# Mixture-of-experts phase 1 without gathers: first-choice rows scattered in the routing block, second-choice rows scattered during the phase

## Chip, cores and metric

One Trainium2 chip, one NeuronCore. The metric is the device time of one execution of the whole program in microseconds (us); a run's figure is compared as the median of several executions. The engines are named as in the profile: PE (TensorE matmul), PEld (its weight loads), DVE (VectorE), ACT (ScalarE), POOL (GpSimd), SP (SyncE, which here only issues DMAs and waits).

## Reference

A "macaron" block over 16 sequences of 256 tokens with 128 features (4096 tokens): a top-2 mixture of experts, then a delta-rule attention with multiscale convolutions, then the same mixture again. What matters here is the mixture. For each of the two choices k of a token:

```python
eid = top_k_idx[:, k]                         # 8 experts
pos_all = jnp.cumsum(onehot, axis=0) - 1      # rank of the token among those of its expert
pos = take_along_axis(pos_all, eid[:, None], axis=1)[:, 0]
valid = pos < capacity                        # capacity 640
disp = zeros((E, capacity, D)).at[eid, pos_c].add(where(valid[:, None], x_flat, 0.0))
gate = silu(einsum('ecd,efd->ecf', disp, wi_gate))
up = einsum('ecd,efd->ecf', disp, wi_up)      # F = 512
expert_out = einsum('ecf,edf->ecd', gate * up, wo)
out = out + where(valid[:, None], ew[:, None] * expert_out[eid, pos_c], 0.0)
```

So every choice has its own table of 8 x 640 = 5120 slots of one row each, and a token's slot for a choice is known only when all tokens ahead of it have been counted.

## The kernel before

`program` (L2499) runs four blocks, one after the other: `route` (L345), `experts` for the first mixture ("e1", phase 1, with `raw` given), `attention` (which also routes the second mixture), and `experts` for the second mixture ("e2", phase 2, `raw` is None). Each block has one instruction stream for each engine; semaphores order the work between engines, and the engines meet at a block's end.

**route.** The 32 tiles of 128 tokens are worked in 4 groups of 8 (GRP). DVE takes the statistics of a group (`statistics`), ranks its logits (`rank`), makes one-hot rows (`one_hot`), keeps running counts (`tally`), and turns the positions that PE counts into slots (`assign`, L467, whose last instruction L478 writes `k.slot`). ACT normalises the rows into `k.xn`. `k.slot[:, j, 0]` is the slot of choice 0 for tile j, `[:, j, 1]` that of choice 1. Then, for the gathers of phase 1, the slots of choice 0 are inverted: DVE's `mark` (L480, with L310 to L322) and PE's `list_spots` (L605) after each group, and, after the last, DVE's L530 and L531 write `k.inv`, the row of `io.table` that belongs in each slot. SP writes the normalised rows as they are into `io.table` (`keep_rows`, L394). POOL scatters the choice-1 rows of the first 22 tiles (EARLY) into `io.queue` (`scatter`, L280: one indirect DMA for each tile of 128 rows, x 131 floats), then waits for `indexed`, and gathers the first three 128-row tiles of expert 0 (`pick_rows`, L302; `gather`, L292, shown in the trace under L294). PE fills idle time with throw-away matmuls (`keep_clock`, L670).

**experts.** 16 steps q: the 8 experts with choice 0, then the 8 with choice 1. In a step 640 rows (5 tiles) come into `xs[q % 4]`, PE transposes them (`turn`, L856; transposes at L866; tiles 0 to 2 are part 0, tiles 3 and 4 part 1), ACT and DVE split them into a high and a low part (L925, L961), and 8 `gate_up` units of six matmuls each (L894 to L896) run, each followed by silu on ACT (L939) and a product on DVE (L998), which raises `hidden` by one. The down projection of step q-1 (`down`, L872) is interleaved with the units of step q. The transposes of step q+1 stand after unit 1 of step q (after unit 5 in step 0).

In phase 1, POOL's stream (L1038 to L1062) sets where rows come from. Choice 0: POOL gathers each 128-row tile from `io.table` by `k.inv` (`pick`, 5 DMAs a step, 40 in all with those of the routing block), and between them it sends the remaining 10 choice-1 scatters (SENT_WITH) and works through `raw.folding` (L182), a generator of 70 pieces of elementwise work that prepares the attention's weights; one `next(folding)` is one piece. After step 7's gathers it works off the rest of the folding. Choice 1: SP waits until all 32 choice-1 scatters have landed (L796), then loads 640 rows of `io.queue` with one plain DMA a step (`load_rows`, L793). SP's stream is in program order (L836 to L848): in iteration q it loads the gate weights of q+2, the rows of q+2, the down weights of q+1, stores step q-1 and clears a table.

Phase 2 has another way for choice 0: `attention` scatters the rows to their slots with `line_up` (L286, trace L288) into `io.line`; SP waits for all 32 of them (L827), loads step 0 in two parts and later steps with plain DMAs; PE runs 50 `keep_clock` matmuls at the start.

Each scatter needs its table cleared first, as unfilled slots must hold zeros (`clear`, L685); in the routing block SP clears `io.queue` (L405).

Of the kernel before, what the change touches and what calls it, by code (L numbers as in the profile page):

```python
# [29 lines left out]
P = 128  # L30
# [49 lines left out]
NL = SLOTS // P  # L80
S_LANE, S_BASE, S_ROW, S_TILE = 0, P, P + NL, P + NL + 1
S_END = S_TILE + NT
CLEARS = 2
ROUND = 1.5 * 2.0 ** 30
EARLY = 22


def shape_constants():

    c = np.zeros((P, C_END), np.float32)  # L90
    p = np.arange(P)
    c[:, C_ID:C_ID + P] = np.eye(P)
    c[:, C_HEAD:C_HEAD + H] = p[:, None] // DH == np.arange(H)[None, :]
    e = np.arange(CHUNK)
    c[:, C_NEG:C_NEG + CHUNK] = -1.0 * (e[None, :] < p[:, None] % CHUNK)
    c[:, C_INC:C_INC + CHUNK] = p[:, None] % CHUNK <= e[None, :]
    c[:, C_IOTA:C_IOTA + E] = np.arange(E)
    c[:, C_TOKEN:C_TOKEN + NT] = p[:, None] + P * np.arange(NT)[None, :] - APART
    c[:, C_TRASH:C_END] = NTOK + p[:, None] + P * np.arange(2 * CT)[None, :]
    return c  # L100


def spot_constants():

    c = np.zeros((P, S_END), np.float32)
    c[:, S_LANE:S_LANE + P] = np.arange(P)
    c[:, S_BASE:S_BASE + NL] = P * (np.arange(NL) - NL)
    c[:, S_ROW] = np.arange(P) + 1
    c[:, S_TILE:S_END] = P * np.arange(NT)
    return c  # L110
# [174 lines left out]

def line_up(pool, k, io, j):  # L286
# [8 lines left out]


def table_rows(table, g):

    return table[1 + g * GRP * P:1 + (g + 1) * GRP * P, :].rearrange("(n p) d -> p n d", p=P)


def pick_rows(pool, table, k, q, dst, begin, end, got):  # L302

    for s in range(begin, end):
        gather(pool, table, k.inv[:, q * CT + s:q * CT + s + 1], dst[:, s, :], got[s] if q % E == 0 else got)


def find_spots(dve, link, place, base, lane):

    link(dve.tensor_scalar(base, place, -(P - 1) / 2.0, ROUND, ALU.add, ALU.add))  # L310
    link(dve.tensor_scalar(base, base, -ROUND, None, ALU.add))
    link(dve.tensor_tensor(lane, place, base, ALU.subtract))


def mark_spots(dve, link, k, g, base, lane, by_lane, by_base, spots, marked):

    dve.tensor_tensor(by_lane, bc(k.spots[:, S_LANE:S_LANE + P].unsqueeze(1), [P, GRP, P]),
                      bc(lane.unsqueeze(2), [P, GRP, P]), ALU.is_equal)
    link(dve.tensor_tensor(by_base, bc(k.spots[:, S_BASE:S_BASE + NL].unsqueeze(1), [P, GRP, NL]),
                           bc(base.unsqueeze(2), [P, GRP, NL]), ALU.is_equal))  # L320
    dve.tensor_scalar(spots[:, :, 0, :], by_base, k.spots[:, S_ROW:S_ROW + 1], None, ALU.mult)
    dve.tensor_tensor(spots[:, :, 1, :], by_base,  # L322
                      bc(k.spots[:, S_TILE + g * GRP:S_TILE + (g + 1) * GRP].unsqueeze(2), [P, GRP, NL]),
                      ALU.mult).then_inc(marked, 1)
# [20 lines left out]
def route(nc, io, keep, raw):  # L345
# [5 lines left out]
    with ExitStack() as ctx:  # L351
# [15 lines left out]
        base, lane, found = sb("base", [P, GRP]), sb("lane", [P, GRP]), sb("found", [P, NL])  # L367
        by_lane, by_base = sb("by_lane", [P, GRP, P], BF16), sb("by_base", [P, GRP, NL], BF16)
        spots = sb("spots", [P, GRP, 2, NL], BF16)
# [7 lines left out]
        sgot, later = sem("sgot"), sem("later")  # L377
# [4 lines left out]
        mgot, based, warmed, indexed = sem("mgot"), sem("based"), sem("warmed"), sem("indexed")  # L382
        marked, listed = sem("marked"), sem("listed")
# [7 lines left out]
        def _(sp):  # L391
            x = io.x.rearrange("(n p) d -> p n d", p=P)

            def keep_rows(g):  # L394
                sp.wait_ge(normed, g + 1)
                sp.dma_start(table_rows(io.table, g), k.xn[:, own(g), :]).then_inc(k.tabled, 16)

# [7 lines left out]
            clear(sp, io.queue, CLEARS, raw.blank, cleared)  # L405
            sp.dma_start(k.spots[:], io.spots).then_inc(sgot, 16)
# [15 lines left out]
        def _(dve):  # L422
# [57 lines left out]
            def mark(g):  # L480
                if not g:
                    dve.wait_ge(sgot, 16)
                find_spots(dve, link, place[:, own(g), 0], base[:], lane[:])
                behind(dve, listed, g)
                mark_spots(dve, link, k, g, base[:], lane[:], by_lane[:], by_base[:], spots[:], marked)

# [27 lines left out]
            mark(0)  # L514
# [3 lines left out]
            mark(1)  # L518
# [4 lines left out]
            mark(2)  # L523
# [52 lines left out]
        def _(pe):  # L576
# [28 lines left out]
            def list_spots(g):  # L605
                pe.wait_ge(marked, g + 1)
                for j in range(GRP):
                    at = g * GRP + j
                    mm = pe.matmul(plist[:, 0:2 * NL], by_lane[:, j, :], spots[:, j, :, :].rearrange("p t a -> p (t a)"),
                                   start=(at == 0), stop=(at == NT - 1))  # L610
                mm.then_inc(listed, 1)

# [18 lines left out]
            list_spots(0)  # L631
# [3 lines left out]
            list_spots(1)  # L635
            count(2)
            keep_clock(pe, k, pidle, 12)
            list_spots(2)
            count(3)
            keep_clock(pe, k, pidle, 10)  # L640
            list_spots(3)
# [5 lines left out]
        def _(pool):  # L647
# [5 lines left out]
            for j in range(EARLY):  # L653
# [8 lines left out]
        return range(chain.num, listed.num + 1)  # L662
# [34 lines left out]
def experts(nc, io, keep, name, raw=None, spent=None):  # L697
# [7 lines left out]
    with ExitStack() as ctx:  # L705
# [4 lines left out]
        width = ROW if raw else WIDE  # L710
# [14 lines left out]
        picked = k.picked  # L725
# [6 lines left out]
        first = k.first if raw else [sem(f"opened{i}") for i in range(2)]  # L732
# [13 lines left out]
        LINED = E if raw else 1  # L746
        SENT_WITH = (0, 0, 0, 0, 2, 2, 3, 3)
# [6 lines left out]
        def picked_in(buffer, end):  # L754
            return len([p for p in range(1, end) if p % NX == buffer])

        def rows_got(q):
            if q >= LINED:
                return 16 * ((q - LINED) // NX + 1)
            return 16 * CT * picked_in(q % NX, q + 1)  # L760
# [31 lines left out]
        def _(sp):  # L792
            def load_rows(q):  # L793
# [4 lines left out]
                if not c:  # L798
                    sp.dma_start(rows_of(q), io.line[e * CAP:(e + 1) * CAP, :].rearrange(
# [1761 lines left out]
```

## Time and profile before

| what | value |
|---|---|
| median of 3 runs | 975.02 us (970.53 to 977.16) |
| profiled execution, its own time | 973.15 us |
| span of the profiled execution | 971.4 us |
| granted TensorE clock, mean of the span | 0.938 |
| busy: PE, PEld, DVE, ACT, POOL | 861.1, 755.1, 551.1, 384.7, 482.0 us |
| PE instructions / POOL instructions | 11862 / 589 |

The span is what the trace shows from the first instruction to the last; 1.75 us of the profiled execution lie around it. A busy PE is not PE at its peak: at half the granted clock a matmul is twice as long and still busy. POOL's rows for indirect DMAs show the time in which it writes the descriptors, not the transfer; the time "to landing" of the table of DMA issues runs from issue to the arrival.

### The profile page before, as it was taken

The page shows a single profiled execution, that of the slowest core. Times are in us where ns is not written, and L with a number is a line of the kernel's source. Part 1 is how long each engine was busy: PE and PEld are TensorE (multiplying, and loading weights), DVE is VectorE, ACT ScalarE, POOL GpSimd, SP SyncE. Part 2 cuts the span into 40 slices and gives each one's busy share as a digit, 9 for nine tenths or more (in the row PEclk, how much of TensorE's full clock was granted, in tenths as well). Part 3 has the DMA queues.
Part 4 walks back from the last instruction along what each step waited for, and adds up shares of the span by engine and source line. Part 5 has one row for each costly group of instructions (what it writes and reads, how often), then busy time and mean ns, then how long its engine had stood idle before and what let it go on. Part 6 is the DMA issues. An engine that isn't in the chain of part 4 may idle for free. (4 is left out here: it accounts for less than half of the span.)

```text
span 971.4 us, 28139 instructions
## 1 busy us (share of the span) xinstructions
PE 861.1 (89%) x11862; PEld 755.1 (78%) x11862; DVE 551.1 (57%) x1680; ACT 384.7 (40%) x790; POOL 482.0 (50%) x589
## 2 busy tenths in 40 slices
PE   8579969999948879998899879988987899999996
PEld 6469969999936657786667657776765699999996
DVE  6845536555445854658385834474456366666662
ACT  5334424444215332365246523561252344444441
POOL 2779998255620002482228712883244444445667
PEclk9689979999978798999999999996978799999999
DMA  9843864442140110012001120011111634435544
GB/s 311 142 126 100 270 223 158 135 127 91 50 128 1 23 28 21 4 23 53 17 4 32 37 79 25 24 37 44 40 37 61 204 115 145 137 121 118 122 86 45
DMA packets 75466, 86.09 MB, mean 89 GB/s; under 512 B 9751, under 2 KB 62147, under 8 KB 74316
## 3 DMA queue, kind: packets, MB, share of 16 engines
q1 hardware_dynamic: 61132, 63.74, 22.1%
q0 software_dynamic: 14208, 20.55, 9.1%
q8 instruction: 94, 1.54, 0.7%
q14 instruction: 32, 0.26, 0.1%
HBM read 46.70 MB, written 34.01 MB: 83 GB/s over the span
## 5 line engine op out<-in xcount | busy, mean ns | idle before, releaser
L998 DVE TENSOR_TENSOR e_hid<-e_sg,e_pu 128x320 f32<-128x320 f32 x256 | 124.8, 488 | 172.5 <-ACT e_sg L939 154.7
L939 ACT ACTIVATE e_sg<-e_pg 128x320 f32<-128x320 f32 x256 | 112.0, 438 | 210.3 <-PE e_pg L896 210.2
L282 POOL DMA_INDIRECT queue<-wide_rows,slot x64 | 66.9, 1045 | 68.0 <-DVE slot L478 16.6
L894 PE MATMUL e_pg<-e_xlo,e_whi 128*128 128x320 f32 x256 | 96.7, 378 | 0.8 <-DVE e_xlo L961 0.8
L882 PE MATMUL e_po<-e_expert,e_hid 128*128 128x128 f32 x640 | 84.4, 276 | 1.3 <-DVE e_hid L998 1.3
L882 PE MATMUL e_po<-expert,e_hid 128*128 128x128 f32 x640 | 84.2, 274 | 0.0
L882 PEld LDWEIGHTS e_po<-e_expert,e_hid 128*128 128x128 f32 x640 | 80.6, 193 | 1.8 <-DVE e_hid L998 1.8
L882 PEld LDWEIGHTS e_po<-expert,e_hid 128*128 128x128 f32 x640 | 80.3, 191 | 0.1
L895 PE MATMUL e_pg<-e_xhi,e_wlo 128*128 128x320 f32 x256 | 79.8, 312 | 0.0
L896 PE MATMUL e_pu<-e_xhi,e_whi 128*128 128x320 f32 x256 | 79.8, 312 | 0.0
L895 PE MATMUL e_pu<-e_xhi,e_wlo 128*128 128x320 f32 x256 | 79.7, 311 | 0.0
L896 PE MATMUL e_pg<-e_xhi,e_whi 128*128 128x320 f32 x256 | 79.5, 311 | 0.0
L894 PE MATMUL e_pu<-e_xlo,e_whi 128*128 128x320 f32 x256 | 79.2, 309 | 0.0
L1089 POOL TENSOR_TENSOR first_rows<-a_inv,a_nmat 128x31 f32<-128x31 f32 (+15 forms) x93 | 49.8, 535 | 58.3 <-DVE a_nmat L1871 51.8
L329 POOL DMA_INDIRECT out<-e_rows,e_token x40 | 61.8, 1546 | 30.6 <-DVE e_rows L977 17.0
L288 POOL DMA_INDIRECT line<-wide_rows,slot x32 | 32.5, 1014 | 74.1 <-PE a_po L1520 51.6
L335 POOL DMA_INDIRECT out<-e_rows,e_token x40 | 38.9, 972 | 56.5 <-DVE e_rows L974 39.0
L341 POOL DMA_INDIRECT token<-e_rows,e_token x40 | 39.4, 984 | 47.0 <-DVE e_rows L972 40.2
L1091 POOL TENSOR_TENSOR a_inv<-a_inv,first_rows 128x31 f32<-128x31 f32 (+15 forms) x93 | 56.2, 604 | 7.3
L294 POOL DMA_INDIRECT expert<-rows,slot x16 | 15.4, 964 | 89.2 <-issue 46.5
L1408 PE MATMUL a_pz<-a_vhi,lag_hi 128*128 128x512 f32 x128 | 56.2, 439 | 2.2 <-DVE a_vlo L1819 2.2
L1408 PE MATMUL a_pz<-a_vlo,lag_hi 128*128 128x512 f32 x128 | 53.5, 418 | 0.0
(351 smaller groups left out, 2142.4 us busy)
## 6 DMA issues: line engine op xcount, KB each, us to landing
expert<-wexp_in SPq DMA_DIRECT2D x14, 512.0 KB, 4.2
e_expert<-wexp_in SPq DMA_DIRECT2D x14, 512.0 KB, 4.2
line<-blank SPq DMA_DIRECT2D x3, 1310.0 KB, 6.4
e_xs<-queue SPq DMA_DIRECT2D x12, 327.5 KB, 4.7
e_xs<-line SPq DMA_DIRECT2D x6, 647.5 KB, 6.0
expert<-wexp_in SPq DMA_DIRECT2D x14, 256.0 KB, 2.7
e_expert<-wexp_in SPq DMA_DIRECT2D x14, 256.0 KB, 2.7
queue<-blank SPq DMA_DIRECT2D x2, 1310.0 KB, 9.6
```

The source lines that it names most:

```text
L282: pool.indirect_dma_start(io.queue, bass.IndirectOffsetOnAxis(ap=k.slot[:, j, 1:2], axis=0), k.xn[:, j, :], None, bounds_check=SLOTS - 1, ...
L329: pool.indirect_dma_start(io.out, bass.IndirectOffsetOnAxis(ap=token, axis=0), src, None, bounds_check=NTOK + SPARE - 1, oob_is_err=True, ...
L341: pool.indirect_dma_start(io.token, bass.IndirectOffsetOnAxis(ap=token, axis=0), src, None, bounds_check=NTOK - 1, oob_is_err=False).then_ ...
L882: mm = pe.matmul(down_bank(tile), hid[par][:, f, s * P:s * P + P], w[par][:, 2, f * P:f * P + P], start=(f == 0), stop=(f == FT - 1))
L894: pe.matmul(out, whi[par][:, i, fs], xlo[par][:, cols], start=True, stop=False)
L895: pe.matmul(out, wlo[par][:, i, fs], xhi[par][:, cols], start=False, stop=False)
L896: pe.matmul(out, whi[par][:, i, fs], xhi[par][:, cols], start=False, stop=True).then_inc(gued, 1)
L939: act.activation(sg[n % 2][:], pg[n % 2][:, 0:HALF], ACT.Silu).then_inc(silued, 1)
L998: dve.tensor_tensor(hid[q % 2][:, f, c * HALF:c * HALF + HALF], sg[n % 2][:], pu[n % 2][:, 0:HALF], ALU.mult).then_inc(hidden, 1)
L1089: link(eng.tensor_tensor(part, bc(inv[:, j:j + 1, 0:j + 1], shape), bc(factor, shape), ALU.mult))
L1091: link(eng.tensor_tensor(rest, rest, part, ALU.add))
L1408: mm = pe.matmul(pz[:, bank, :].rearrange("p (s l) -> p s l", s=SEQS), w[:, kind + lag, :], x[:, :, start:start + P], start=first, stop=last)
```

## The change

Choice 0 of phase 1 gets the layout of phase 2. A new table `io.front` of 5120 rows takes the choice-0 rows; POOL scatters all 32 tiles into it in the routing block (`front`), in the place of the 22 choice-1 scatters and three gathers; the block clears `io.front` first and `io.queue` later. SP waits for all 32 (`k.fronted`) at the start of phase 1, then loads all rows plainly. The inversion (`mark`, `list_spots`, `k.inv`), `io.table` and its writes, and all 40 gathers go. The 32 choice-1 scatters are sent by POOL in the first half of phase 1: scatter j waits until `hidden` has reached 3j/2+1, and two pieces of the folding follow each. Phase 1 also starts with 50 `keep_clock` matmuls, as phase 2 does.

```diff
+def front(pool, k, io, j):
+    pool.indirect_dma_start(io.front, bass.IndirectOffsetOnAxis(ap=k.slot[:, j, 0:1], axis=0),
+                            k.xn[:, j, :], None, bounds_check=SLOTS - 1, oob_is_err=False).then_inc(k.fronted, 16)
...
@@ route, sync
-            clear(sp, io.queue, CLEARS, raw.blank, cleared)
-            sp.dma_start(k.spots[:], io.spots).then_inc(sgot, 16)
+            clear(sp, io.front, CLEARS, raw.blank, cleared)
...
-            sp.dma_start(io.table[0:1, :], raw.blank[0:1, 0:ROW]).then_inc(k.tabled, 16)
-            keep_rows(0)
-            keep_rows(1)
-            keep_rows(2)
-            keep_rows(3)
+            clear(sp, io.queue, CLEARS, raw.blank, k.emptied)
...
@@ route, vector
-            mark(0)
             factor(3)
             assign(1)
             rank(2)
-            mark(1)
             one_hot(2)
             tally(2)
             assign(2)
             rank(3)
-            mark(2)
             one_hot(3)
...
             assign(3)
-            mark(3)
-            dve.wait_ge(listed, NGRP)
-            link(dve.tensor_copy(found[:], plist[:, 0:NL]))
-            dve.tensor_tensor(k.inv[:], found[:], plist[:, NL:2 * NL], ALU.add).then_inc(indexed, 1)
...
@@ route, tensor
-            list_spots(0)
...
@@ route, gpsimd
-            for j in range(EARLY):
+            for j in range(NT):
                 if j % GRP == 0:
                     pool.wait_ge(normed, j // GRP + 1)
                     pool.wait_ge(slotted, j // GRP + 1)
-                scatter(pool, k, io, j, k.queued[0])
-            pool.wait_ge(indexed, 1)
-            pool.wait_ge(k.tabled, 16 * (NGRP + 1))
-            pick_rows(pool, io.table, k, 0, first_rows(k, ROW), 0, OPEN_TILES, k.first)
+                front(pool, k, io, j)
...
@@ experts, sync
-            if raw:
-                sp.wait_ge(first[CT - 1], 16)
-            else:
-                sp.wait_ge(k.lined, 16 * NT)
-                for part, begin, end in ((0, 0, OPEN_TILES), (1, OPEN_TILES, CT)):
-                    sp.dma_start(rows_of(0)[:, begin:end, :], io.line[begin * P:end * P, :].rearrange(
-                        "(s p) d -> p s d", p=P)).then_inc(first[part], 16)
-                load_rows(1)
+            sp.wait_ge(k.fronted if raw else k.lined, 16 * NT)
+            for part, begin, end in ((0, 0, OPEN_TILES), (1, OPEN_TILES, CT)):
+                sp.dma_start(rows_of(0)[:, begin:end, :], lines[begin * P:end * P, :].rearrange(
+                    "(s p) d -> p s d", p=P)).then_inc(opened[part], 16)
+            load_rows(1)
             sp.dma_start(w[1][:].rearrange("p a b -> p (a b)"), io.wexp[P:2 * P, :]).then_inc(wgot[1], 16)
-            if not raw:
-                load_rows(2)
-                load_rows(3)
+            load_rows(2)
+            load_rows(3)
             for q in range(NQ):
                 if q + 2 < NQ:
                     load_gates(q + 2)
-                if max(LINED, NX) <= q + 2 < NQ:
+                if NX <= q + 2 < NQ:
                     load_rows(q + 2)
...
@@ experts, tensor
-            if not raw:
-                keep_clock(pe, k, pu[1], 50)
+            keep_clock(pe, k, pu[1], 50)
             turn(0, 0)
...
@@ experts, gpsimd
                 folding = raw.folding(pool, k, folded)
-                for q in range(3):
-                    pick(q)
-                sent = EARLY
-                for q in range(3, E):
-                    rows_read(pool, q - NX)
-                    for n in range(CT):
-                        pick_rows(pool, io.table, k, q, rows_of(q), n, n + 1, picked[q % NX])
-                        next(folding)
-                    for _ in range(SENT_WITH[q]):
-                        send(sent, sent + 1)
-                        sent += 1
-                        next(folding)
-                assert sent == NT
+                pool.wait_ge(k.emptied, 16 * CLEARS)
+                for j in range(NT):
+                    pool.wait_ge(hidden, 3 * j // 2 + 1)
+                    send(j, j + 1)
+                    next(folding)
+                    next(folding)
                 for _ in folding:
                     pass
                 pool.wait_ge(queued, 16 * NT)
```

## Rows read from the trace of the kernel before

**Rows 1.** Windows by stage: busy us of each engine, granted clock, DMA share, GB/s.
```profile
20.00:54.00 34.00, 21.17 (x153) 16.18 (x153) 27.72 (x154) 11.09 (x27) 25.61 (x25) 0.70 0.78 148
54.00:155.00 101.00, 88.04 (x640) 86.03 (x638) 50.27 (x119) 39.91 (x91) 90.39 (x127) 0.93 0.56 173
155.00:262.00 107.00, 107.00 (x831) 106.69 (x831) 60.50 (x156) 44.16 (x102) 57.65 (x63) 1.00 0.40 123
```

**Rows 2.** What PE waited for from 54 to 300 us: total, times, longest.
```profile
PE e_pt L866 <- DMA e_xs<-table,inverse: 11.8, 3, 8.4
```

**Rows 3.** Timeline of POOL, routing block: start, length; first and last of 22 scatters.
```profile
20.45 1.15 POOL L282 DMA_INDIRECT queue<-wide_rows,slot  x1 [16.59 <-DVE slot L478]
...
48.55 1.00 POOL L282 DMA_INDIRECT queue<-wide_rows,slot  x1 [0.30 <-issue]
```

**Rows 4.** Timeline of DVE, routing block: last slots, and the inverted list.
```profile
45.49 0.17 DVE L478 TENSOR_SCALAR slot<-r_place 128x16 uint32<-128x16 f32 x1
...
49.50 0.20 DVE L531 TENSOR_TENSOR inverse<-r_found,r_plist 128x40 uint32<-128x40 f32 x1
```

**Rows 5.** Timeline of POOL: end of the attention's scatters, phase 2's first scatter.
```profile
757.37 0.97 POOL L288 DMA_INDIRECT line<-wide_rows,slot  x1 [0.30 <-issue]
758.64 0.98 POOL L288 DMA_INDIRECT line<-wide_rows,slot  x1 [0.30 <-issue]
771.20 0.97 POOL L282 DMA_INDIRECT queue<-wide_rows,slot  x1 [11.58 <-DVE e_hid L998]
```

**Rows 6.** Timeline of PE in phase 2, start to the transposes of step 8.
```profile
753.01 7.17 PE L674 MATMUL e_pu<-const 128*128 128x256 bf16 x50 [2.40 <-PEq L1110]
764.44 0.47 PE L866 MATMUL e_pt<-const,first_rows 128*128 128x128 f32 x1 [4.26 <-DMA first_rows<-line]
...
767.88 0.61 PE L894 MATMUL e_pg<-e_xlo,e_whi 128*128 128x320 f32 x1
...
851.52 0.71 PE L866 MATMUL e_pt<-const,first_rows 128*128 128x128 f32 x5
```

**Rows 7.** DMA issues: count, KB each, median us to landing.
```profile
expert<-wexp_in SPq DMA_DIRECT2D x14, 256.0 KB, 2.7
first_rows<-queue SPq DMA_DIRECT2D x4, 327.5 KB, 4.1
queue<-wide_rows,slot POOLq DMA_INDIRECT x64, 2.5
first_rows<-line SPq DMA_DIRECT2D x1, 388.5 KB, 3.2
```

**Rows 8.** Timeline of PE in phase 1: first matmul, transposes of steps 5 to 8.
```profile
56.70 0.38 PE L894 MATMUL e_pg<-e_xlo,e_whi 128*128 128x320 f32 x1 [0.50 <-DVE e_xlo L961]
...
108.44 0.71 PE L866 MATMUL e_pt<-const,e_xs 128*128 128x128 f32 x5
...
120.49 0.71 PE L866 MATMUL e_pt<-const,e_xs 128*128 128x128 f32 x5
...
141.12 1.33 PE L866 MATMUL e_pt<-const,e_xs 128*128 128x128 f32 x5 [8.40 <-DMA e_xs<-table,inverse]
...
155.13 0.71 PE L866 MATMUL e_pt<-const,first_rows 128*128 128x128 f32 x5
```

**Rows 9.** Timeline of POOL in phase 1: first piece of the folding, last pieces.
```profile
70.67 1.01 POOL L189 TENSOR_TENSOR wtap<-taps,wqkv 128x384 f32<-128x384 f32 x1
...
157.64 3.12 POOL L252 CAST lag_hi<-full 128x384 fp32r<-128x384 f32 x6
160.84 6.09 POOL L259 TENSOR_TENSOR lag_lo<-full,lag_hi 128x384 fp32r<-128x384 f32 x6
```

**Rows 10.** Groups by line, POOL's indirect DMAs from 70.6 to 167 us: busy, mean ns, idle before.
```profile
L294 POOL DMA_INDIRECT e_xs<-table,inverse x19 | 18.9, 997 | 3.1 <-issue 3.1
L282 POOL DMA_INDIRECT queue<-wide_rows,slot x10 | 10.3, 1031 | 1.7 <-issue 1.7
L294 POOL DMA_INDIRECT first_rows<-table,inverse x5 | 5.2, 1042 | 0.8 <-issue 0.8
```

More of the change, by code:

```diff
@@ L294, in gather @@
     pool.indirect_dma_start(dst, None, table, bass.IndirectOffsetOnAxis(ap=index, axis=0)).then_inc(got, 16)
[L297 to L324, printed above, removed]
 def add_up(pool, io, token, src, stored):
@@ L376, in route @@
         xgot, cleared, cgot, wiped = [sem(f"xgot{i}") for i in range(NGRP)], sem("cleared"), sem("cgot"), sem("wiped")
-        sgot, later = sem("sgot"), sem("later")
+        later = sem("later")
         summed, centred = sem("summed"), sem("centred")
@@ L478, in assign @@
                 dve.tensor_scalar(k.slot[:, own(g), :], place[:, own(g), :], float(SLOTS), None, ALU.add).then_inc(slotted, 1)
[L480 to L485, printed above, removed]
             dve.memset(warm[:], 0.0).then_inc(warmed, 1)
@@ L603, in count @@
                           start=False, stop=True).then_inc(placed, 1)
[L605 to L611, printed above, removed]
             pe.wait_ge(warmed, 1)
@@ L656, in _ @@
                     pool.wait_ge(slotted, j // GRP + 1)
[L657 to L662 removed]
+                front(pool, k, io, j)
+        return range(chain.num, warmed.num + 1)
 def first_rows(k, width):
@@ L731, in experts @@
         stored = [[sem(f"stored{i}") for i in range(NR)], k.delivered] if raw else k.stored
-        first = k.first if raw else [sem(f"opened{i}") for i in range(2)]
+        opened = [sem(f"opened{i}") for i in range(2)]
         FIRST_PART = OPEN_TILES * P
@@ L752, in rows_of @@
             return xs[q % NX]
-        def picked_in(buffer, end):
-            return len([p for p in range(1, end) if p % NX == buffer])
         def rows_got(q):
-            if q >= LINED:
-                return 16 * ((q - LINED) // NX + 1)
-            return 16 * CT * picked_in(q % NX, q + 1)
+            return 16 * ((q - 1) // NX + 1)
         def stores(q):
@@ L856, in turn @@
             def turn(q, part):
-                if q >= LINED:
-                    pe.wait_ge(xgot[q % NX], rows_got(q))
-                elif q:
-                    pe.wait_ge(picked[q % NX], rows_got(q))
+                pe.wait_ge(xgot[q % NX] if q else opened[part], rows_got(q) if q else 16)
                 behind(pe, xsplit, 2 * q - 1 + part if q else 0)
                 for s in range(OPEN_TILES if part else 0, CT if part else OPEN_TILES):
-                    if not q and (raw or s in (0, OPEN_TILES)):
-                        pe.wait_ge(first[s if raw else part], 16)
                     at = s % OPEN_TILES * P
@@ L1014, in _ @@
         def _(pool):
-            def pick(q):
-                rows_read(pool, q - NX)
-                pick_rows(pool, io.table, k, q, rows_of(q), 0 if q else OPEN_TILES, CT, picked[q % NX] if q else first)
             def send(begin, end):
@@ L1072, in _ @@
                 all_stored(pool, c)
-        return range(wgot[0].num, (stored[0][NR - 1] if raw else indexed).num + 1)
+        return range(wgot[0].num, opened[1].num + 1)
 def behind(eng, sem, value):
@@ L2458, in __init__ @@
         self.xn, self.x = self.wide[:, :, 0:ROW], self.wide[:, :, ROW:WIDE]
-        self.written, self.tabled = m.sem("written"), m.sem("tabled")
+        self.written, self.emptied, self.fronted = m.sem("written"), m.sem("emptied"), m.sem("fronted")
         self.queued = [m.sem(f"queued{i}") for i in range(2)]
@@ L2462, in __init__ @@
         self.stored = [[m.sem(f"stored{c}{i}") for i in range(4)] for c in range(TOPK)]
-        self.picked = [m.sem(f"picked{i}") for i in range(NX)]
         self.fetched = m.sem("fetched")
@@ L2466, in __init__ @@
         self.first_rows = m.sb("first_rows", [P, CT * WIDE])
-        self.first = [m.sem(f"first{s}") for s in range(CT)]
-        self.spots, self.inv = m.sb("spots", [P, S_END]), m.sb("inverse", [P, NL], U32)
         self.w = m.sb("expert0", [P, 3, F])
@@ L2491, in __init__ @@
         self.out = nc.dram_tensor("out", (NTOK + SPARE, D), F32, kind="ExternalOutput").ap()
-        self.spots = given("spots")
         self.queue, self.line = scratch("queue", SLOTS, ROW), scratch("line", SLOTS, WIDE)
-        self.table = scratch("table", NTOK + 1, ROW)
+        self.front = scratch("front", SLOTS, ROW)
         self.rows = scratch("rows", SLOTS + 1, D)
```

34 lines of the change are left out of this document (4 added, 30 removed).

## Prediction

> **What bounds the kernel now.** I read the trace in this order: windows by stage, PE's waits, then the timelines of PE and POOL in the stages that the diff touches. From 155 to 262 us PE is busy all of 107 us at a granted clock of 1.00: that stage has nothing to give [rows 1]. From 54 to 155, the half of phase 1 that still gathers, PE is busy 88.04 of 101 us, while POOL is at 90.39 [rows 1]. PE's waits say why: 11.8 us in three waits for gathered rows, 8.4 of them in one [rows 2]. That one ends at 141.12, at the transposes for step 7; without it they would have stood at 132.7 [rows 8]. So POOL, which gathers, scatters and folds weights in one stream, sets the end of this half. An undisturbed step is 120.49 - 108.44 = 12.05 us [rows 8]. The step from 141.12 to 155.13 took 14.01 with no wait in it: after the long wait the same five transposes take 1.33 us instead of 0.71, that is TensorE's lower level (1.2 GHz instead of 2.4), and it costs 14.01 - 12.05 = 1.96 us [rows 8]. In the routing block the last slots stand at 45.66 and the inverted list at 49.70 [rows 4]; the first real matmul of phase 1 is at 56.70 [rows 8].
>
> The change moves three things on this path: when phase 1 starts, the gather waits inside it, and the time at which choice 1's rows are complete. I call the time of phase 1's first matmul S, and follow it to the transposes for step 8 (155.13 before), the first that need all 32 choice-1 scatters. Behind them both kernels do the same work on a busy PE, so the shift there is the shift of the end.
>
> **1. Start of phase 1, S.** Before, 22 scatters start from 20.45 to 48.55, one per (48.55 - 20.45)/21 = 1.338 us; only the first waits for slots, the others follow 0.30 us behind the one ahead [rows 3]. So POOL's own pace sets them, not the routing arithmetic. Now 32 must go ahead of phase 1, each of the same 128 rows of 131 floats. Ten more at 1.338 put the start of the 32nd at 48.55 + 13.4 = 61.9. Removing the four `mark` steps and the inversion brings the last slots forward on DVE, but POOL takes tiles 24 to 31 only after 20.45 + 24 x 1.338 = 52.6, and the slots were there at 45.66 even before: this saving is worth nothing. The inversion's tail (45.66 to 49.70) goes too, and POOL's pace is what is late next. At the best pace of the trace, 758.64 - 757.37 = 1.27 at the end of the attention [rows 5], all 31 gaps would put the 32nd at 59.8.
>
> From the last scatter's start to the first matmul phase 2 shows the same sequence (landing, SP's wait, load of three tiles, transposes, splits): 758.64 to 767.88, 9.24 us [rows 5, 6]. Phase 1's rows are narrower (131 floats against 259), 197 KB for three tiles against 388.5 KB; that load took 3.2, a 256 KB one 2.7 [rows 7], so I take off 0.6 (between 0 and 1.0). S = 61.9 + 9.24 - 0.6 = 70.6, which is 13.9 later than 56.70. Its bounds are 59.8 + 8.2 = 68.0 and 61.9 + 9.24 = 71.2, or 11.3 to 14.5 later.
>
> The 50 new `keep_clock` matmuls cost 7.17 us in phase 2 and ended 4.26 us before the data [rows 6]; I cost them at nothing under the same cover. The rival below removes that cover.
>
> The Trainium skill, SBUF — State Buffer, section "Who interferes with whom", says that DVE in its two-port modes and GpSimd lock each other out of a shared port pair, so that GpSimd can't write descriptors meanwhile. By that rule the gap between 1.338 and 1.27 is DVE's, the removed `mark` work gives it back, and the start comes 2.1 us earlier: 984 instead of 986 us on the profiled execution's footing. The two paces agree with it as far as they go.
>
> **2. From S to the transposes for step 8, without a wait.** Before: 155.13 - 56.70 = 98.43 [rows 8], with 11.8 us of gather waits and the slow stretches behind them. With plain loads phase 2 does the same eight steps in 851.52 - 767.88 = 83.64 [rows 6], its slow start included. Gain: 14.8 us. All the gather waits are in it. SP's row loads for steps 1 to 7 are queued as in phase 2, so I expect none of them late.
>
> **3. The choice-1 scatters.** They are the new risk, since all 32 now stand in phase 1, with two folding pieces behind each, in POOL's order. What POOL needs: before, from the first piece at 70.67 to the end of the last at 160.84 + 6.09 = 166.93 it was never idle for long, 96.26 us, with all 70 pieces and 34 indirect DMAs [rows 9, 10]. The DMAs took 34.4 busy and 5.6 idle, 40.0 us or 1.18 each [rows 10]. So the folding is 56.3 us; its last 8 pieces are two of L252 (a third of 3.12) and L259's 6.09, 7.1 together [rows 9]; the first 62 take 49.2. Up to the start of the 32nd scatter POOL does 31 scatters and these 62 pieces: 31 x 1.18 + 49.2 = 85.7 us. The first starts 771.20 - 767.88 = 3.3 behind the first matmul, as in phase 2 where it also waits for `hidden` [rows 5, 6]. The pacing by `hidden` asks for 3 units in two scatters, 1.5 eighths of a 12.05 us step, 2.26 us each; POOL needs 85.7/31 = 2.76. So POOL lags its pacing throughout and sets the time: 32nd scatter at S + 89.0, landed 2.5 later, step 8's rows loaded 4.1 later [rows 7]: S + 95.6. PE is there at S + 83.64. A wait of 12.0 us takes the place of the 8.4 us one. The old wait ended with the last gathers; here it ends with the last scatter.
>
> Bounds: with the routing block's pace (1.338 instead of 1.18) 4.9 more, with a 2.7 us load 1.4 less: 10.6 to 16.9. While SP waits for the scatters, the down weights of step 7, the store of step 5, a table clear and the gate weights of step 9 queue behind it. They are needed in steps 8 and 9, so I cost this at nothing; if PE did not wait anyway, it would be bounded by one load, 2.7 us [rows 7].
>
> **4. After the wait** PE is at its lower clock for a while, as after the 8.4 us wait: 1.96 us more, 0 to 2.0. Before, that loss lay ahead of 155.13 and is in the 98.43.
>
> **5. What costs nothing.** The clear of `io.queue` stays two DMAs on SP and moves behind the weight loads, in the place of four table writes; POOL needs it only at S + 3.3. The table of constants, PE's `list_spots` and `io.table` go beside POOL's scatters. From step 8 on POOL has 57.65 us of work in 107 [rows 1], and the rest of the folding (7.1 us) stands far ahead of the first delivery.
>
> **Sum.** 13.9 - 14.8 + 12.0 + 2.0 = +13.1 us. The profiled execution, 973.15 with 1.75 around its span, becomes 986.2; it was 1.9 below the median of the runs, on which the same sum gives 988.1. I predict 987. The bounds give 11.3 - 14.8 + 10.6 + 0 = +7.1 to 14.5 - 14.8 + 16.9 + 2.0 = +18.6, so 980 to 993.
>
> **Rivals.**
> - *Not slower: the scatters keep up.* If POOL follows the pacing, the 32nd goes at unit 47, within step 5, and the rows of step 8 are there in time. Then terms 3 and 4 are 0, and -0.9 is left: 972 to 974, no change. It decides at (83.64 - 3.3 - 6.6)/31 = 2.38 us for one scatter and two pieces. For it: a pacing is written in, and 15 of the pieces are short. Against it: 2.76 from rows that include all pieces under the same load. Chance 0.13.
> - *Later start: the blocks meet only when POOL's last scatter is done.* Then PE's 50 matmuls begin at 62.9, end at 70.1, and with 767.88 - 764.44 = 3.4 [rows 6] S is 73.5: +16 in all, 989; with those matmuls all at half clock, at most another 7.2 us. For it: PE runs dry in the routing block some 20 us ahead of POOL. Against: in phase 2 these matmuls began at 753.01, when five of the last scatters were still to run, the last at 758.64 [rows 5, 6]. Chance 0.14.
> - *Faster scatters in the routing block, by the port rule above:* -2.1, 984. Its mechanism is POOL's spacing at 1.27 instead of 1.338. Chance 0.06.
> - *The change doesn't do what it says:* gathers remain, or a row load comes late in each step; nothing in the diff speaks for it. 0.03, on either side.
>
> **Numbers.** Forecast 0.64. About 1% is what a measurement of this kernel can tell from no change, 9.8 us or 984.8. Three quarters of the forecast's own range lie above it: 0.48, with 0.14 of the later start and 0.03 of the rest 0.65 slower. The scatters that keep up, a quarter of the forecast and most of the rest give 0.31 for within 1%; 0.04 is left for faster. The range reaches down to 976, leaving most of the keeping-up case out, and up to 995.
>
> **What would show it.** The profile after should show 32 scatters at some 1.3 us without gaps from 20.45 to about 62; PE's first expert matmul near 70.6; no PE wait in steps 1 to 6; POOL without idle time from S + 3 until the folding ends; one wait of about 12 us at the transposes for step 8, put down to the load of `queue` rows, ending near 166; 107 us of steady PE behind it. I am wrong if the wait is under 5 us (POOL's pace), or if S is under 65 (the scatters' pace).

## Result and profile after

Over ten executions each, the kernel after took 994.6 us at the median (991.8 to 1000.6), the kernel before 977.7 (970.5 to 982.0). The ratio is 1.0187, 95% interval 1.0156 to 1.0219: about 18 us slower. Forecast were 13.1 us on the profiled execution's footing, 987.0 us in all. The direction came as forecast, and up to the attention the places lie within 1 to 4 us of the forecast ones; some 5 us more are lost further back, in a stage whose code the diff does not touch. The profiled execution of the kernel after took 994.64 us (span 992.7, granted clock 0.923). Its span grew by 21.3 us, more than the +7.1 to +18.6 to which the prediction's bounds added up.

The rows follow the steps of the prediction. In the code after, L768 are the transposes (L866 before), L796 the first expert matmul (L894), L593 `keep_clock` (L674), L273 the new scatter of choice 0 and L267 that of choice 1 (L282).

Timeline of POOL after: first and last scatter of choice 0 in the routing block, first and last of choice 1 in phase 1 (start, length, idle time before it and what ended that).

```profile
20.73 1.15 POOL L273 DMA_INDIRECT front<-wide_rows,slot  x1 [16.87 <-DVE slot L426]
...
61.01 0.97 POOL L273 DMA_INDIRECT front<-wide_rows,slot  x1 [0.30 <-issue]
72.73 0.97 POOL L267 DMA_INDIRECT queue<-wide_rows,slot  x1 [10.76 <-DVE e_hid L899]
...
161.04 0.98 POOL L267 DMA_INDIRECT queue<-wide_rows,slot  x1 [0.17 <-issue]
```

Where 22 scatters stood in [rows 3], 32 stand one behind the other, only the first waiting for slots, the others 0.30 us behind the one ahead: (61.01 - 20.73)/31 = 1.30 us each. In phase 1 the last of the 32 scatters goes at 161.04, again without a wait worth the name: POOL's own pace, (161.04 - 72.73)/31 = 2.85 us for a scatter and its two pieces, sets it.

Timeline of PE after: the throw-away matmuls at the start of phase 1, its first real work, and the transposes for step 8 and step 9.

```profile
46.43 7.60 PE L593 MATMUL e_pu<-const 128*128 128x256 bf16 x50 [6.77 <-PEq L312]
...
66.02 0.47 PE L768 MATMUL e_pt<-const,first_rows 128*128 128x128 f32 x1 [11.99 <-DMA first_rows<-front]
...
69.47 0.61 PE L796 MATMUL e_pg<-e_xlo,e_whi 128*128 128x320 f32 x1
...
166.56 1.32 PE L768 MATMUL e_pt<-const,first_rows 128*128 128x128 f32 x5 [9.89 <-DMA first_rows<-queue]
...
180.25 0.71 PE L768 MATMUL e_pt<-const,e_xs 128*128 128x128 f32 x5
```

S, the first matmul, is at 69.47 (56.70 in [rows 8]), forecast 70.6. The transposes for step 8 waited 9.89 us and stand at 166.56, forecast a wait of 12.0 and 166.2. They take 1.32 us where the row after them takes 0.71: TensorE came out of the wait at its lower level (1.2 instead of 2.4 GHz), and the step took 180.25 - 166.56 = 13.69 us instead of the 12.05 of an undisturbed one.

What PE waited for after, from 40 to 300 us (total, times, longest).

```profile
PE e_pt L768 <- DMA first_rows<-front: 12.0, 1, 12.0
...
PE e_pt L768 <- DMA first_rows<-queue: 9.9, 1, 9.9
...
PE e_pg L796 <- DVE e_xlo L862: 1.9, 1, 1.9
```

The 11.8 us of gathered rows in [rows 2] are gone; one wait for the plain load of choice 1 stands in their place. The last line is a wait in step 1 that the prediction did not have. Ahead of the split of the rows (`e_xlo`) DVE split weights (`e_wlo`, L854): one such instruction took 2.73 us while POOL worked on two pieces of the folding, where it took 0.69 us at the same place of phase 2, without the folding.

Timeline of SP after: the load of step 8's rows, and the attention's first load of the table of tokens.

```profile
163.36 0.37 SPq L713 DMA_DIRECT2D first_rows<-queue  x1
...
288.64 0.38 SPq L1093 DMA_DIRECT2D expert<-token  x1
```

The same row before:

```profile
275.55 0.38 SPq L1203 DMA_DIRECT2D expert<-token  x1
```

So the attention begins 288.64 - 275.55 = 13.09 us later, where the sum gave +13.1 for the end. That they agree to 0.1 us is luck: errors of 1 to 4 us cancelled (below), and in a second execution of the kernel before the same load stood 2.3 us later. The instructions of the two programs are the same from here on. But the last scatter onto `line` stands at 758.64 before [rows 5] and 21.4 us later after:

```profile
780.02 0.97 POOL L279 DMA_INDIRECT line<-wide_rows,slot  x1 [0.30 <-issue]
```

From there to the end of the span it is 971.4 - 758.64 = 212.8 us before and 992.7 - 780.02 = 212.7 after. So 8.3 us were lost in the attention of these two executions.

Windows after, by stage as in [rows 1], and the attention from its first load to its last scatter (stretch, length, busy us and instructions of PE, PEld, DVE, ACT, POOL, granted clock, DMA share, GB/s).

```profile
20.00:54.00 34.00, 23.14 (x159) 18.44 (x157) 17.52 (x130) 12.01 (x29) 25.66 (x26) 0.70 0.47 161
54.00:155.00 101.00, 86.80 (x632) 84.91 (x632) 52.76 (x115) 38.67 (x87) 82.49 (x118) 0.92 0.58 185
155.00:262.00 107.00, 97.11 (x739) 96.53 (x738) 55.75 (x144) 41.31 (x95) 50.36 (x55) 0.95 0.40 123
...
288.64:780.02 491.38, 431.17 (x8575) 337.69 (x8576) 281.62 (x840) 195.50 (x358) 187.41 (x269) 0.91 0.13 36
```

The attention before:

```profile
275.55:758.64 483.09, 423.47 (x8575) 330.99 (x8576) 281.13 (x840) 195.61 (x358) 186.45 (x269) 0.93 0.13 36
```

The same 8575 matmuls take 7.7 of the 8.3 us more, DVE, ACT and POOL within 1 us what they took. What grew is the duration of matmuls, and the granted clock fell from 0.93 to 0.91. At two levels, a clock c over a time T means 2 x (1 - c) x T at the lower one: 68 us before, 88 us after.

What PE waits for by name did not grow in sum: it is idle 59.6 us before and 60.2 after, and the part of this in which it stands still with no releaser in the table of waits ("issue") went from 14.0 to 17.4 us. The largest such line from 255 to 800 us, after and before (L1370 and L1480 are the same line of code):

```profile
PE a_po L1370 <- issue: 4.9, 3, 2.8
```

```profile
PE a_po L1480 <- issue: 4.5, 6, 1.6
```

The longest went from 1.6 to 2.8 us. In PE's timeline, after, it stands here; before, PE stood still for 0.40 us in the same group of 128 matmuls:

```profile
472.88 0.24 PE L1370 MATMUL a_po<-a_nmat,a_kn 32*32 32x32 f32 x2 [2.81 <-issue]
```

```profile
453.49 1.15 PE L1480 MATMUL a_po<-a_nmat,a_kn 32*32 32x32 f32 x112 [0.40 <-issue]
```

The table of DMA queues has the cause, after:

```profile
q8 instruction: 94, 1.54, 0.6%
```

94 packets carry 1.54 MB of instructions, 16.4 KB each. That is 256 instructions of 64 bytes, the size and number that the Trainium skill gives in "Runtime: NRT & Kernel Launch", section "Instruction fetch mechanics"; it calls the crossing of a block "mostly hidden". From 40 to 300 us that agrees with the trace, where PE has no stall of this kind; in the attention the measured stalls say otherwise. There the 256 instructions of a block, 128 pairs of a weight load and a matmul, are worked off in some 3.6 us where it is densest, and the trace has the time of each transfer: the one ahead of the 2.81 us stall ran from 470.43 to 471.59, and PE went on at 472.88. In the twelve profiles of this text the attention has 204 such stalls, and each of them ends 1.2 to 1.6 us behind the end of a transfer of this queue. So PE stands still where its instructions come late. Ahead of the attention the change takes 32 `list_spots` matmuls from PE's stream and adds 50 `keep_clock` ones: 18 more, so each block ends at another instruction of the attention.

### The profile page after: what moved, and what is told of

Its sections match the earlier page's. It is cut to its first block and busy times, and to the rows that moved or that the text cites. A ratio compares the mean times of both kernels' runs of the same rounds, so it can differ in the third digit from the quotient of the medians.

```text
span 992.7 us, 28172 instructions
## 1 busy us (share of the span) xinstructions
PE 872.5 (88%) x11880; PEld 765.5 (77%) x11880; DVE 543.9 (55%) x1650; ACT 384.6 (39%) x790; POOL 476.5 (48%) x581
## 3 DMA queue, kind: packets, MB, share of 16 engines
q8 instruction: 94, 1.54, 0.6%
## 5 line engine op out<-in xcount | busy, mean ns | idle before, releaser
L796 PE MATMUL e_pg<-e_xlo,e_whi 128*128 128x320 f32 x256 | 96.8, 378 | 2.5 <-DVE e_xlo L862 2.3
L267 POOL DMA_INDIRECT queue<-wide_rows,slot x64 | 67.7, 1058 | 58.9 <-DVE e_hid L899 23.4
L796 PE MATMUL e_pu<-e_xlo,e_whi 128*128 128x320 f32 x256 | 79.3, 310 | 0.0
L1298 PE MATMUL a_pz<-a_vhi,lag_hi 128*128 128x512 f32 x128 | 58.3, 455 | 4.7 <-DVE a_vlo L1709 4.7
```

What stands on the lines that cost most here:

```text
L267: pool.indirect_dma_start(io.queue, bass.IndirectOffsetOnAxis(ap=k.slot[:, j, 1:2], axis=0), k.xn[:, j, :], None, bounds_check=SLOTS - 1, ...
L796: pe.matmul(out, whi[par][:, i, fs], xlo[par][:, cols], start=True, stop=False)
L1298: mm = pe.matmul(pz[:, bank, :].rearrange("p (s l) -> p s l", s=SEQS), w[:, kind + lag, :], x[:, :, start:start + P], start=first, stop=last)
```

## Experiments

There were two questions: does POOL's pace, and nothing else in the change, make the 13 us, and what lengthens the attention? For the second there were three theories: tiles that moved to other addresses with the removed ones, POOL's folding, and the length of PE's instruction stream.

**One piece of folding behind each scatter** (`one_piece`), the kernel after with

```diff
                     next(folding)
-                    next(folding)
```

> The changed kernel with one piece of the folding behind each of the 32 choice-1 scatters instead of two. Theory (POOL's order makes the 9.89 us wait at step 8): a scatter and one piece need about 1.97 us, less than the pacing's 2.26, so the 32nd scatter goes with unit 47, some 68 us behind the first matmul, the rows of step 8 land near 145 us, and PE does not wait at 156.7: the wait of 9.89 and the 1.64 us of lower clock behind it go, and the end of phase 1 (SP's first load of the token table, at 288.64 after the change, 275.55 before) comes near 277. Rival (the wait is the scatters' landing or SP's queue, not POOL's order): the wait stays above 5 us and that load above 284.

Measured 978.7 us (975.2 to 986.8), ratio 1.0028 (1.0001 to 1.0056). Its waits of PE from 60 to 300 us have no wait for step 8:

```profile
PE e_pt L768 <- DMA first_rows<-front: 12.2, 1, 12.2
...
PE e_pt L768 <- DMA e_xs<-front: 0.7, 1, 0.7
```

and the transposes of step 8 stand in PE's timeline at

```profile
156.09 0.71 PE L768 MATMUL e_pt<-const,first_rows 128*128 128x128 f32 x5
```

In this execution phase 1 began at 71.77, so step 8 came 84.3 us behind it, where the prediction's second term has 83.64. The wait is made by the folding between the scatters. The ratios differ by about 1.6%: 9.9 us of wait, 1.6 of lower clock behind it, and 2.9 on the way from S to step 8 (87.2 us in the kernel after). Yet its attention still took 490.4 us: neither the wait nor the spread of the folding lengthens it.

**The removed tiles kept as padding** (`pad`), the kernel after with

```diff
+        self.spots, self.inv = m.sb("spots", [P, 201]), m.sb("inverse", [P, 40], U32)
```

> The changed kernel with the two kept tiles that it removed (804 and 160 bytes a partition) allocated again and unused, so that every tile of the attention and of phase 2 lies where it lay before. Up to the attention the same as the changed kernel. Theory A (TensorE's granted clock falls at other places of the attention, whatever the addresses): the attention, from SP's first load of the token table to the start of the last line scatter, lasts anything between 480 and 494 us (before 483.1, changed 491.4), and the ratio stays within 1.010 to 1.025. Theory B (addresses): it lasts 483 within 1, and the ratio falls to 1.013.

Measured 995.1 us, ratio 1.0207 (1.0159 to 1.0255), attention 489.5 us: the addresses of the tiles are not it.

**The kernel before once more** (`before_again`), unchanged.

> The kernel before, unchanged, for a second look at the attention. Theory A (the granted clock falls at places that differ from one execution to the next): the attention lasts 480 to 494 us, and not 483.1 again; the routing block and phase 1 repeat within 0.5 us. Theory B (addresses or code): 483 within 1.

Measured 972.85 us, attention 481.3 us, so the 483.1 above was no single case, though 481.3 lies outside "483 within 1" too. Phase 1 did not repeat within 0.5 us: SP's first load of the token table stood at 277.82 instead of 275.55. So single profiles of one kernel differ by some 2 us at such places.

**Fewer pieces between the gathers** (`fewer_pieces`), the kernel before with 10 pieces in steps 3 to 7 instead of 25:

```diff
-                        next(folding)
+                        if n in (0, 3):
+                            next(folding)
```

> The kernel before with 10 instead of 25 pieces of the folding between the gathers of steps 3 to 7 (behind gathers 0 and 3 of a step instead of each); the others run behind the last scatter. Theory (POOL's order of work, not the gathers as such, makes the 8.4 us wait at step 7): 15 pieces of some 0.8 us less ahead of step 7's gathers, so the wait falls from 8.40 to under 1 us, the 1.96 us of lower clock behind it go as well, and SP's first load of the token table comes about 10 us earlier, near 265; ratio about 0.989, if the attention takes as long as before. Rival (the gathers bound it by themselves, 5 a step with their landing): the wait stays above 4 us.

Measured 964.8 us (960.4 to 967.3), ratio 0.9879 (0.9826 to 0.9932): faster than both kernels. Its waits of PE from 40 to 300 us show what is left of the 11.8 us of [rows 2], and its timeline the transposes of step 8, at 155.13 in [rows 8]:

```profile
PE e_pt L866 <- DMA e_xs<-table,inverse: 4.2, 2, 2.6
```

```profile
144.16 0.71 PE L866 MATMUL e_pt<-const,first_rows 128*128 128x128 f32 x5
```

The expectation of less than 1 us at step 7 held; the 4.2 us stand at the first steps, where the gathers are close behind the start. So the gathers were not the trouble of the kernel before: the folding ahead of them in POOL's stream was, and 10.97 us come back by moving it, without another layout.

**The stream as long as before** (`same_length`), the kernel after with

```diff
-            keep_clock(pe, k, pu[1], 50)
+            keep_clock(pe, k, pu[1], 32 if raw else 50)
```

> The changed kernel with 32 instead of 50 of the throw-away matmuls at the start of phase 1, so that PE's instruction stream is as long ahead of the attention as in the kernel before (the change took 32 matmuls of the inversion out and put 50 in: 18 more). Theory C (PE's instructions come in blocks, and PE stalls where a block is late; 18 matmuls more move these places in the attention to ones with a longer stall, behind which TensorE's clock falls): the attention lasts 481 to 486 us as in the three profiles of the kernels with the old length (483.1, 481.3, 486.1), the waits put down to issue have none over 2 us, and the ratio falls from 1.019 to about 1.013 (the 13.1 us of the blocks ahead). Theory A (clock at random places): the attention stays at 489 to 492 or scatters, the ratio stays at 1.019.

Measured 988.3 us, ratio 1.0131 (1.0097 to 1.0166). Phase 1 began at 69.06 and waited 10.0 us at step 8 as in the kernel after, and no stall was over 1.8 us, as expected; the attention, 486.5 us, just missed the expected 481 to 486. By the two ratios, each against the kernel before as timed beside it, 18 throw-away matmuls at the start, under a wait of 12 us, cost some 5.5 us far behind them (0.56%, with an interval of 0.47 to either side).

**The kernel before with 18 matmuls more** (`before_longer`):

```diff
-            keep_clock(pe, k, pidle, 6)
+            keep_clock(pe, k, pidle, 15)
...
-            keep_clock(pe, k, pidle, 12)
+            keep_clock(pe, k, pidle, 21)
```

> The kernel before with 18 more throw-away matmuls in the routing block, where PE idles 3.7 and 3.9 us (9 ahead of the second count, 9 ahead of the third group's list). Theory C: the attention takes the changed kernel's length, 488 to 492 us, with a wait put down to issue of some 2.8 us at the state products, and the ratio is 1.005 to 1.008, though nothing of the change is in it; routing block and phase 1 end within 1 us of before. Theory A or a cause in the change itself: 481 to 486 and a ratio of 1.000.

Measured 982.4 us, ratio 1.0078 (1.0047 to 1.0110), attention 488.4 us. SP's first load of the token table came at 277.71, 2.2 us later than in the first profile of the kernel before and as in the second. Its stalls from 255 to 800 us have the row of the kernel after, at the same line under its older number:

```profile
PE a_po L1480 <- issue: 4.9, 5, 2.8
```

**One piece, and the stream as long as before** (`one_piece_same`): both edits.

> The changed kernel with one piece of the folding behind each scatter and 32 throw-away matmuls. Theory C and POOL's order together: no wait at step 8, SP's first load of the token table near 276.5 as with one piece alone, the attention 481 to 486; ratio 0.996 to 1.000 (one piece alone gave 1.0028). If C is wrong: 1.003 again.

Measured 970.5 us, ratio 0.9981 (0.9955 to 1.0007), against 1.0028 with the longer stream; attention 478.8 us against 490.4, even shorter than expected.

**Only 24 scatters of choice 0** (`fronts24`). It leaves the choice-0 rows of the last eight tiles out.

```diff
-            for j in range(NT):
+            for j in range(24):
...
-            sp.wait_ge(k.fronted if raw else k.lined, 16 * NT)
+            sp.wait_ge(k.fronted if raw else k.lined, 16 * (24 if raw else NT))
```

> The changed kernel with only the first 24 tiles scattered into the front table, and SP waiting for 24: it leaves the choice-0 rows of the last 8 tiles out. Theory (POOL's pace of 1.28 us a scatter sets the start of phase 1, not the slots): first matmul of phase 1 at 69.47 - 8 x 1.276 = 59.3, within 0.7; PE's wait for the rows falls from 12.0 to about 2. Rival (the block's end, the slots or the load set it): later than 62.

Measured 990.6 us, once. Its scatters, in POOL's timeline, and PE's timeline from the throw-away matmuls to the first real one:

```profile
23.05 1.15 POOL L273 DMA_INDIRECT front<-wide_rows,slot  x1 [19.20 <-issue]
...
52.62 0.97 POOL L273 DMA_INDIRECT front<-wide_rows,slot  x1 [0.30 <-issue]
```

```profile
41.21 5.62 PE L593 MATMUL e_pu<-const 128*128 128x256 bf16 x50 [0.50 <-PEq L312]
57.58 0.47 PE L768 MATMUL e_pt<-const,first_rows 128*128 128x128 f32 x1 [10.76 <-DMA first_rows<-front]
...
61.02 0.60 PE L796 MATMUL e_pg<-e_xlo,e_whi 128*128 128x320 f32 x1
```

The time of the start was missed: this execution's first scatter was 2.3 us later than in the kernel after. The distances hold: (52.62 - 23.05)/23 = 1.29 us a scatter, and 61.02 - 52.62 = 8.40 us from the last to the first matmul, against 69.47 - 61.01 = 8.46. POOL's scatters set S. PE's wait stayed at 10.8 us, as the throw-away matmuls too began 5.2 us earlier.

**A longer stream still** (`one_block` with 160 matmuls, 128 more than before; `half_block` with 96, 64 more than before). If only the places of the blocks' ends counted, 128 pairs, one block, should give them back.

```diff
-            keep_clock(pe, k, pu[1], 50)
+            keep_clock(pe, k, pu[1], 160 if raw else 50)
```

> Edit: the kernel after, with 160 keep_clock matmuls in place of 50 while the routing is made, so that TensorE's stream ahead of the attention has 128 bf16 matmuls more than the kernel before's. One transfer of instructions carries 16.4 KB, which is 128 pairs of a weight load and a matmul, if each of the two takes 64 bytes: the attention then meets the ends of these transfers at the places of the kernel before again. Theory (places of the late transfers): the attention is back at 478 to 487 us, the last scatter onto line at 766 to 776 us, ratio 1.010 to 1.015; the start moves by 0 to 1 us, since 160 matmuls end near 67 us and the first data arrive at 66. Rival (a shorter stream ahead of the attention is simply faster, whatever its place): the attention takes 489 to 496 us, ratio 1.019 or more.

> Edit: the kernel after, with 96 keep_clock matmuls in place of 50, so that TensorE's stream ahead of the attention has 64 bf16 matmuls more than the kernel before's, half of what one transfer of instructions carries. Theory (places of the late transfers): the stalls that the profile shows as issue stand at other places in the attention than in either kernel, and its length is between 478 and 496 us; the theory can't say where. Rival (a shorter stream is simply faster): the attention takes 489 to 496 us, ratio 1.019 or a little more, and no less than with 50 matmuls.

`one_block` took 988.2 us, ratio 1.0118 (1.0053 to 1.0182), and `half_block` 989.9 us, ratio 1.0140 (1.0085 to 1.0194). Phase 1 of `one_block` began at 70.47, 1.0 later than after, and its transposes of step 8 stood at 166.36. Both attentions are shorter than that of the kernel after, against the rival that a shorter stream is simply faster; of the ratios only that of `one_block` excludes the rival's 1.019. With 487.75 us `one_block` misses the forecast 478 to 487 by a little, its ratio lies within the forecast, and the place of the last scatter, 775.94, too. What the theory says of the places holds: counted from the program's end, all 19 stalls of the attention in `one_block` stand within one matmul of a place where a kernel with no matmul more has one, none of the 85 in the kernels with 18 more does, and none of the 13 in `half_block`.

The attention of all profiled executions, from the first load of `token` to the last scatter onto `line`, its longest stall, and a part of it picked around the 2.81 us stall above: 1400 matmuls, the same in each kernel (469.35 to 523.42 in the kernel after, 453.91 to 504.64 before).

| kernel | matmuls ahead, against before | attention us | granted clock | longest stall us | the 1400 matmuls, us | of these at the lower clock |
|---|---|---|---|---|---|---|
| one_piece_same | +0 | 478.8 | 0.94 | 1.8 | 50.5 | 0.0 |
| before_again | +0 | 481.3 | 0.94 | 1.7 | 49.9 | 0.0 |
| before | +0 | 483.1 | 0.93 | 1.6 | 50.7 | 0.0 |
| fewer_pieces | +0 | 486.1 | 0.94 | 1.7 | 50.2 | 0.0 |
| same_length | +0 | 486.5 | 0.92 | 1.8 | 50.1 | 0.0 |
| half_block | +64 | 487.2 | 0.92 | 2.2 | 48.4 | 0.0 |
| one_block | +128 | 487.8 | 0.92 | 1.6 | 49.9 | 0.0 |
| before_longer | +18 | 488.4 | 0.92 | 2.8 | 55.8 | 7.6 |
| pad | +18 | 489.5 | 0.92 | 2.5 | 53.2 | 3.4 |
| one_piece | +18 | 490.4 | 0.90 | 2.8 | 54.9 | 6.4 |
| after | +18 | 491.4 | 0.91 | 2.8 | 54.1 | 5.3 |
| fronts24 | +18 | 496.2 | 0.91 | 3.1 | 54.8 | 6.8 |

All five with 18 matmuls more are longer than all others. Whole attentions scatter by several us, so the weight lies on the timed pairs and on these 1400 matmuls: there the five take 53.2 to 55.8 us and the other seven 48.4 to 50.7. Each of the five has its stall of 2.5 to 3.1 us at L1370 there, and the clock falls in the five alone: during this stall in one, and within 0.9 us of its end in the others (in the kernel after at 473.77).

## Why the prediction was wrong

**Start, S.** +13.9 forecast, +12.8 found. POOL's pace was 1.30 us instead of 1.338, and the way from the last scatter's start to the first matmul 8.46 instead of 8.64 us. The mechanism held, as `fronts24` shows. Without the `mark` work the prediction's rival had 1.27 us; the trace went half of the way, 0.04 us a scatter or 1.2 us over the 31 gaps, and the difference lies in single scatters (the longest 1.61 us before, 1.47 after; most take 0.97 in both). The rule of the Trainium skill, SBUF — State Buffer, section "Who interferes with whom", agrees with the direction, but the trace does not show which DVE instruction, if any, held these few up.

**S to step 8 without a wait.** 83.64 us forecast. In `one_piece`, where the wait is gone, it is 84.3. In the kernel after PE reached the place 166.56 - 9.89 - 69.47 = 87.2 us behind S, 1.9 us of the 3.6 too many in the wait for `e_xlo` shown above, most of the rest by a lower clock behind it (0.84 and 0.96 in the two steps from 75.84 to 96.25, where phase 2 has 1.00). Phase 2, the model, has no folding on POOL beside these steps; "no PE wait in steps 1 to 6" failed.

**The new wait.** 12.0 us forecast, 9.9 found, below the lower bound of 10.6, as PE came 3.6 us later and the last scatter at S + 91.6 instead of S + 89.0. That POOL falls behind its pacing held: with one piece less behind each scatter it does not, and the wait goes. This was the decision between the forecast and the rival of the scatters that keep up, and it fell as forecast.

**Lower clock behind the wait.** 1.96 us forecast, 13.69 - 12.05 = 1.64 found.

**The sum up to there** is 12.8 - 1.3 + 1.6 = 13.1 us, with 97.09 instead of 98.43 us from S to the transposes: errors of 1 to 4 us in the terms that cancelled, so the right sum is partly luck. Timed with PE's stream at the old length, the same change costs 1.31%, 12.8 us.

**The step that failed** is the sentence "Behind them both kernels do the same work on a busy PE, so the shift there is the shift of the end". The work is the same; its time is not, so the term for everything behind step 8, put at nothing, was worth 8.3 us in the first two profiles. In the attention PE is busy 423 of 483 us at a clock of 0.93, it stops where its instructions come late, and its clock can fall behind such a stop. Where that happens depends on how many instructions stand ahead. The edit that moved these places was booked at nothing for its own place, where that was right: 50 `keep_clock` matmuls under the wait for the first rows. Of the 18 by which they exceed the removed `list_spots`, three pairs of timed kernels show the price: 1.0187 against 1.0131, 1.0028 against 0.9981, and 1.0078 against 1, that is 0.5 to 0.8% or 5 to 8 us, each with an interval of 3 to 5 us to either side. The first of these and the 12.8 us above are the two parts of the 18 us.

**What stays open.** That the stalls are late instructions is shown by their times and places. That the clock falls because of the longest of them rests on the 1400 matmuls of the table, where it falls in the five kernels with the long stall and in none of the others; why it falls behind some stops and not behind others is open. So is why the transfers at some places come later than at others. It also isn't all: `same_length`, with the old length and the old places, has 486.5 us and a clock of 0.92 in its one profile, and `one_block` is like it. What these two lose shows in another stretch (684.56 to 704.96 in `same_length`): 15.1 to 15.9 us in the three profiles without the change and without added matmuls, 17.7 to 21.6 in all others. Of the 8.3 us between the two first profiles this stretch has 6.5 and the 1400 matmuls 3.3; the rest of the attention gives 1.6 back.

**Rivals.** The later start fell: PE's throw-away matmuls began at 46.43 while POOL had twelve scatters still to start. The blocks did wait for POOL, 6.77 us of PE's time in the timeline above, but only until its sequencer had passed its last scatter on, at 46.2, and not until that scatter ran. The change does what it says.

## What to carry to other kernels

Where one engine's stream feeds two consumers, price the order of that stream before changing the layout: leaving 15 pieces of folding for later gained 1.2% with the old gathers, while the new layout moved the same work in front of another consumer and lost 1.3%. A shift worked out at the end of the changed stage is the shift of the end only if the rest is bound by something that does not depend on timing; where a later stage runs at a clock below 1.00 with gaps, give it a term with both signs. A change in the number of instructions moves the places at which a later stage of short instructions waits for new ones. Throw-away instructions under a wait are free where they stand, but compare them over the whole program too, at several counts.

## What the runs showed of the hardware

PE stops where its instructions come late: in the attention, where 256 instructions can pass in some 3.6 us, all 204 stalls that no semaphore explains, of 0.15 to 3.1 us, ended 1.2 to 1.6 us behind the end of a 16.4 KB transfer on the instruction queue. Adding 128 pairs ahead left these stalls at the same instructions, adding 18 or 64 moved them. Eighteen small bf16 matmuls thereby changed a stage of 8575 matmuls, 220 us further on, by 0.5 to 0.8% of the program's time in three timed pairs, in part through the granted clock (0.93 to 0.91 in the two first profiles).

An indirect DMA of 128 rows behind another costs POOL 0.97 us and 0.30 us of gap most of the time, whichever rows it moves (choice 0 in the routing block, the attention's in [rows 5]), and single ones up to 1.61.
